# Eight of sixteen weight subtractions moved from VectorE to GpSimd in an attention and mixture-of-experts kernel

## What was changed

GpSimd does the subtraction of the even chunks, in a helper `wide_left` that is called at four places of its round; VectorE keeps the odd chunks. The semaphore that counted the subtractions becomes a pair, one for each engine, and every wait on it follows.

```diff
--- before.py
+++ after.py
@@ -255,7 +255,8 @@
         s_stage_wide = [sem(f"s_stage_wide{n}") for n in range(STAGES)]
         s_stage_narrow = [sem(f"s_stage_narrow{n}") for n in range(NARROW_STAGES)]
         s_minus = sem("s_minus")
-        s_left_ps, s_lo = sem("s_left_ps"), sem("s_lo")
+        s_left_ps = sem("s_left_ps")
+        s_lo = [sem("s_lo_pool"), sem("s_lo_dve")]
         s_mid, s_last_ps, s_last = sem("s_mid"), sem("s_last_ps"), sem("s_last")
         s_down = [sem(f"s_down{n}") for n in range(DOWN_SLOTS)]
         s_down_used = sem("s_down_used")
@@ -353,7 +354,7 @@
                 wait(sp, s_last_ps, c - NARROW_STAGES + 1)
                 sp.dma_start(stage_narrow[c % NARROW_STAGES], gate_up[c, :, WIDE:]
                              ).then_inc(s_stage_narrow[c % NARROW_STAGES], 16)
-                wait(sp, s_lo, c - STAGES + 1)
+                wait(sp, s_lo[c % 2], (c - STAGES) // 2 + 1)
                 sp.dma_start(stage_wide[c % STAGES], gate_up[c, :, 0:WIDE]).then_inc(s_stage_wide[c % STAGES], 16)
 
             load_x(0)
@@ -410,7 +411,8 @@
                         load_weights(c + STAGES)
                     if p == 0 and i == FIRST_ROUND:
                         sp.wait_ge(s_last, WEIGHT_CHUNKS)
-                        sp.wait_ge(s_lo, WEIGHT_CHUNKS)
+                        for half_ in s_lo:
+                            sp.wait_ge(half_, WEIGHT_CHUNKS // 2)
                     if p % 3 == 0 and p < 9 and runs_tiles(m):
                         if p < 6:
                             load_rows(m, p // 3 + 2, chosen(0, par, p // 3 + 2))
@@ -550,8 +552,19 @@
                         in_=pad_row[:, :], in_offset=None,
                         bounds_check=last_row, oob_is_err=False).then_inc(s_pad_sent, 16)
 
+            def wide_left(i, lo, hi):
+
+                for p in range(lo, hi):
+                    c = weight_chunk(i, p, 1)
+                    if c is not None and c % 2 == 0:
+                        pool.wait_ge(s_stage_wide[c % STAGES], 16 * (c // STAGES + 1))
+                        pool.wait_ge(s_hi, 2 * c + 2)
+                        pool.tensor_tensor(gu_wide[:, 2 * c + 1, :], stage_wide[c % STAGES],
+                                           gu_wide[:, 2 * c, :].bitcast(fp32), ALU.subtract).then_inc(s_lo[0], 1)
+
             def round_(i, par, m, pair):
                 tiles = runs_tiles(m)
+                wide_left(i, 0, 1)
                 if tiles and not (isinstance(m, int) and m == 0):
                     send_back(m - 1, 2)
                 if last_round(i):
@@ -559,6 +572,7 @@
                     send_padding()
                 if has(i, 2):
                     root(1, i - 2)
+                wide_left(i, 1, 5)
                 if tiles and not (isinstance(m, int) and m == 0):
                     send_back(m - 1, 3)
                 if has(i, 2):
@@ -571,8 +585,10 @@
                 if tiles:
                     send_back(m, 0)
                     send_back(m, 1)
+                wide_left(i, 5, 10)
                 if has(i, -1):
                     root(0, i + 1)
+                wide_left(i, 10, 12)
             rounds(pool, round_)
 
             def group_(m, tiles):
@@ -971,7 +987,8 @@
                 tiles = runs_tiles(m)
                 if isinstance(m, int) and m == 0:
                     pe.wait_ge(s_last, WEIGHT_CHUNKS)
-                    pe.wait_ge(s_lo, WEIGHT_CHUNKS)
+                    for half_ in s_lo:
+                        pe.wait_ge(half_, WEIGHT_CHUNKS // 2)
                     pe.wait_ge(s_sel, 2)
                     rows_transposed(0, 0)
                 for p in range(12):
@@ -1394,11 +1411,11 @@
 
 
                     c = weight_chunk(i, p, 1)
-                    if c is not None:
+                    if c is not None and c % 2:
                         dve.wait_ge(s_stage_wide[c % STAGES], 16 * (c // STAGES + 1))
                         dve.wait_ge(s_hi, 2 * c + 2)
                         dve.tensor_tensor(gu_wide[:, 2 * c + 1, :], stage_wide[c % STAGES],
-                                          gu_wide[:, 2 * c, :].bitcast(fp32), ALU.subtract).then_inc(s_lo, 1)
+                                          gu_wide[:, 2 * c, :].bitcast(fp32), ALU.subtract).then_inc(s_lo[1], 1)
                     if tiles:
                         multiply(m, n, k)
                         if k == 0:
```

## The program it belongs to

```python
def attn(base, Wq, bq, Wk, bk, Wv, bv, Wo, bo):       # 2 heads of 128
    q, k, v = relu(base @ Wq.T + bq), relu(base @ Wk.T + bk), relu(base @ Wv.T + bv)
    scores = einsum('bhqd,bhkd->bhqk', q, k) * scale
    y = einsum('bhqk,bhkd->bhqd', softmax(scores), v)
    return relu(y @ Wo.T + bo)

def ffn(x, router_w, gate_w, up_w, down_w):           # 8 experts, best 2 per token
    xf = x.reshape(-1, 256)
    top_v, top_i = top_k(xf @ router_w.T, 2)
    probs = softmax(top_v)
    combine = sum(one_hot(top_i, 8) * probs[..., None], axis=1)
    g = einsum('th,efh->etf', xf, gate_w)             # f is 688, h is 256
    u = einsum('th,efh->etf', xf, up_w)
    y = einsum('etf,ehf->eth', silu(g) * u, down_w)
    return einsum('te,eth->th', combine, y)

x = base                                              # 16 x 256 x 256, bf16
x = x + layernorm(attn(layernorm(x), ...))
x = x + layernorm(ffn(layernorm(x), ...))             # f32
```

## Baseline

| | before |
|---|---|
| profiled execution, own time | 696.48 us |
| its span | 694.7 us |
| PE busy | 572.5 us (82%) |
| DVE busy | 419.6 us (60%) |
| ACT busy | 402.5 us (58%) |
| POOL busy | 276.4 us (40%) |
| wide subtractions, DVE (L1400) | 16, 1216 to 1226 ns each, from 15.5 to 102.6 us |
| square roots, POOL (L480) | 48, median 718 ns, largest 1618 ns |

### One profiled run, no edit

The page is one execution under the profiler, slowest core; times in us unless marked ns, Lnnn a source line. Parts: engine busy times, 40 slices in busy tenths (PEclk is TensorE's granted clock), DMA queues, the critical chain, the costliest instruction groups (busy, mean ns, idle before and its releaser), DMA issues. The chain is left out here.

```text
span 694.7 us, 14561 instructions
## 1 busy us (share of the span) xinstructions
PE 572.5 (82%) x3454; PEld 437.5 (63%) x3454; DVE 419.6 (60%) x1988; ACT 402.5 (58%) x1123; POOL 276.4 (40%) x338
## 2 busy tenths in 40 slices
PE   4766673899999999999999999999879999999200
PEld 2433332677778787777777777777657888887200
DVE  3899987778786776868677776845421222222170
ACT  5787763667575766756575666646434444444181
POOL 3012353154454535455353534445363332223271
PEclk9987975799999999999999999999999999999755
DMA  4554663466666666656666666656556767776595
GB/s 149 167 147 127 212 215 123 119 156 156 150 162 150 146 168 156 165 136 164 155 147 158 157 145 153 164 138 158 136 144 157 159 165 160 166 158 153 150 264 108
DMA packets 78143, 108.74 MB, mean 157 GB/s; under 512 B 9568, under 2 KB 43488, under 8 KB 78064
## 3 DMA queue, kind: packets, MB, share of 16 engines
q1 hardware_dynamic: 60000, 85.24, 41.9%
q0 software_dynamic: 18064, 22.56, 19.8%
HBM read 80.89 MB, written 26.88 MB: 155 GB/s over the span
## 5 line engine op out<-in xcount | busy, mean ns | idle before, releaser
L808 PE MATMUL bank<-arena 128*128 128x256 f32 (+1 forms) x852 | 224.6, 386 | 0.9 <-ACT arena L627 0.9
L787 PE MATMUL bank<-gu_wide,xT_buf 128*128 x568 | 176.8, 433 | 1.1 <-ACT xT_buf L622 0.6
L1313 DVE TENSOR_TENSOR arena<-arena,bank 128x256 f32<-128x256 f32 (+1 forms) x213 | 82.3, 387 | 144.2 <-ACT arena L616 143.0
L616 ACT ACTIVATE arena<-bank 128x256 f32<-128x256 f32 (+1 forms) x213 | 77.3, 363 | 155.9 <-PE bank L787 155.8
L808 PEld LDWEIGHTS bank<-arena 128*128 128x128 f32 (+1 forms) x852 | 146.0, 191 | 15.5 <-issue 2.1
L539 POOL DMA_INDIRECT expert_sum<-y_buf,meta x71 | 112.0, 1577 | 19.2 <-issue 10.6
L787 PEld LDWEIGHTS bank<-gu_wide,xT_buf 128*128 128x128 f32 x568 | 103.5, 192 | 18.3 <-issue 1.8
L480 POOL TENSOR_TENSOR ln_std<-ln_var,half 128x2 bf16<-128x2 bf16 x48 | 38.9, 810 | 168.1 <-DVE ln_var L1037 81.9
L627 ACT ACTIVATE arena<-bank 128x128 f32<-128x128 f32 (+1 forms) x426 | 94.1, 277 | 2.4 <-PE bank L796 2.4
L796 PE MATMUL bank<-identf,arena 128*128 128x128 f32 (+1 forms) x426 | 81.8, 274 | 14.1 <-DVE arena L1313 14.1
L516 POOL TENSOR_TENSOR pace<-half 128x1 bf16<-128x1 bf16 x87 | 18.5, 213 | 182.2 <-ACT y_buf L637 139.6
(11 more groups left out here) (193 smaller groups left out, 893.4 us busy)
## 6 DMA issues: line engine op xcount, KB each, us to landing
arena<-in_down_dram SPq DMA_DIRECT2D x213, 256.0 KB, 2.8
arena<-in_gate_up_dram SPq DMA_DIRECT2D x16, 512.0 KB, 3.6
tile_rows<-dispatched SPq DMA_DIRECT2D x71, 65.0 KB, 2.2
work<-in_base_dram SPq DMA_DIRECT2D x32, 128.0 KB, 2.6
out_dram<-work POOLq DMA_DIRECT2D x16, 256.0 KB
expert_sum<-y_buf SPq DMA_DIRECT2D x16, 256.0 KB, 3.5
gu_narrow<-expert_sum SPq DMA_DIRECT2D x8, 512.0 KB, 7.2
out_dram<-gu_narrow POOLq DMA_DIRECT2D x8, 512.0 KB, 7.6
```

The source lines that it names most:

```text
L616: act.activation(gated[k], ps_gu[k][:, 0:w], ACT.Silu).then_inc(s_gated, 1)
L787: last = pe.matmul(ps_gu[k][:, 0:w], x[:, n % 2, q // parts], weights.rearrange("p a n -> p (a n)"), start=(q == 0), stop=(q == CHUNKS * p ...
L808: last = pe.matmul(ps_out, hT[0:size, K % 2, q, :], down_w[0:size, K % DOWN_SLOTS, q * DIM:(q + 1) * DIM], start=(k == 0 and q == 0), stop ...
L1313: dve.tensor_tensor(gated[k], gated[k], ps_gu[k][:, w:2 * w], ALU.mult).then_inc(s_h, 1)
```

## Timing with the edit

Slower: a run takes 0.73% more time than it did.

The changed kernel took 702.89 us (median of 4 runs, 701.13 to 703.66), the kernel before beside it 697.54 us (4 runs). The ratio is 1.0073, with a 95% interval from 1.0052 to 1.0093: slower by 0.5 to 0.9%. The forecast was 695.7 us.

A forecast was written before the change was run, and what follows sets the result against it. VectorE was taken to set the pace until about 120 us. A gain of 6.4 us, less 1.5 for a late square root and 2.8 for engines disturbing each other, saved about 2.1 us: 695.7 us, range 692.0 to 700.5.

The forecast's parts named there:

- VectorE sets the pace up to 120 us: Six rounds without expert tiles: VectorE busy 17.11 of 18.00 us between 54 and 72 us; gains there move the end.
- the eight removed subtractions: Eight subtractions of 1.22 us taken off VectorE, 9.8 us, of which 6.4 us was counted as saved.
- the share of 65%: Part of the 9.8 us counted as gain, as one subtraction lies in the startup and other engines' latencies fill gaps.
- One GpSimd subtraction at 2.1 us: Estimated from a GpSimd fill of 512 columns in 0.515 us; eight make 17 us, for which GpSimd has idle time.
- the square root behind the chunk in round 3: GpSimd's root for the next batch, behind the subtraction, would end at about 76.1 us, costing 1.5 us.
- The cost of the two engines disturbing each other: Each GpSimd subtraction was taken to hold up VectorE by 0.35 us on average, 2.8 us in all.
- The only sign read for it: A GpSimd row transfer took 1.90 us beside a VectorE subtraction, where the one before took 0.97.
- The other way: Two-input GpSimd operations shut VectorE out, eight times about 1.5 us, 12 us lost; about 701 us; slower by over 0.2%: 0.28.
- the late root: The 1.5 us loss forecast in round 3 from GpSimd's square root standing behind the subtraction.

## Afterwards

### Why the prediction was wrong

The main cause: while GpSimd ran a subtraction of 2.34 us, VectorE's bf16 scalings and two-input additions stood still until it ended (two scalings that had begun 0.1 us ahead of it went through), and so VectorE paid on average 1.26 us for each subtraction of 1.22 us that it was relieved of. In the trace of the changed kernel the instructions that met the eight GpSimd subtractions were 10.1 us longer, and that is more than the 6.4 us that the missing ones gave. With only eight columns on GpSimd, in the same places and with the same waits, the kernel took 689.3 us; with all 1,024 it took 702.9; before the change 697.2 to 697.5. The kernels with fewer columns leave out a part of the subtraction, and TensorE's work is as long.

- That VectorE sets the pace up to 120 us and that a gain or loss there moves the end: right. The first expert tile started at 126.7 us instead of 122.7, and behind it both executions took 572 us.
- That the eight removed subtractions, 9.8 us, would give 6.4 us: right. They gave about 6.4 us in the trace of the changed kernel, and the first tile came 6.0 us earlier with eight columns on GpSimd. That the number came out so exactly is luck, since the share of 65% was a guess. The rest went where VectorE waits anyway: for ScalarE's exponential at 23 us, for ScalarE at 35 us, for the router logits of TensorE at 98 us.
- One GpSimd subtraction at 2.1 us: 2.34 measured, near enough.
- That the square root behind the chunk in round 3 would be late by 1.5 us: wrong. VectorE was held up at the addition in front of the variance until GpSimd had finished, so GpSimd was free again when the variance came. VectorE waited 0.86 us for the root, as before (0.87).
- The cost of the two engines disturbing each other, set at 0.35 us for each subtraction, 2.8 us in all: this is the step that failed. It was 1.26 us each, 10.1 in all. The only sign read for it was a row transfer of GpSimd that took 1.90 instead of 0.97 us beside a VectorE subtraction. It was 0.93 us longer, and only 1.06 us of it lay beside that subtraction: nearly a full wait. It was taken as a mild slowing, and the price was set without a row.
- The other way, that a two-input operation on GpSimd shuts VectorE out for most of its length: named, and right in its mechanism. It set 1.5 us for each, where 1.26 was measured, and came to about 701 us with an unpriced part hidden in gaps. The same sum with 10.1 in place of 2.8, and without the late root, gives 697.8 - 6.4 + 10.1 = 701.5 us. The range ended at 700.5 us and so left out the time of this way itself.

The trace of the kernel before had a clearer sign. Four square roots of GpSimd took 1.60 to 1.62 us instead of 0.72, and each began while VectorE ran one of its subtractions. One of them:

```profile
78.93 1.22 DVE L1400 TENSOR_TENSOR gu_wide<-arena,gu_wide 128x1024 fp32r<-128x1024 f32 x1
...
79.10 1.60 POOL L480 TENSOR_TENSOR ln_std<-ln_var,half 128x2 bf16<-128x2 bf16 x1 [4.55 <-DVE ln_var L1037]
```

The subtraction ended at 80.15 us and the root at 80.70, 0.55 us later, which is less than the 0.72 us of a whole root. So the root got hardly anywhere beside it: already before the change a two-input operation of VectorE kept one of GpSimd out almost wholly.

The hold has a sharp form. A two-column addition that takes 0.16 us took 2.77 and ended with the GpSimd instruction. Cut into four pieces of 0.72 us, the subtraction let one VectorE instruction through behind each piece, and the kernel took the same 702.89 us. With 512 columns (1.26 us each) it took 693.8 us. When VectorE did all sixteen subtractions as well, it took 707.5 us, 10.3 more than the kernel before: the loss does not depend on the work that was moved. Reductions were not touched: a reduction of 1,024 columns took 1.22 us in the middle of a GpSimd subtraction.

The Trainium skill, page "SBUF — State Buffer", section "Who interferes with whom", states this: VectorE in its faster two-port modes contends with GpSimd for a shared port pair, and whichever issues first keeps it for its whole instruction; VectorE's operations with two inputs in SBUF contend with a GpSimd instruction that reads SBUF; a reduction never contends. The traces agree for the subtraction on what is held: 2.77 us against 0.16 for an addition of two inputs, 1.22 us unchanged for a reduction. On who goes first they agree in part. Where the subtraction of VectorE began 0.04 us ahead, that of GpSimd took 3.39 us instead of 2.34; but the addition of 2.77 us also began ahead by its record, by 0.39 us, and was held. For a one-input multiplication on GpSimd the hold for the whole instruction does not appear: three VectorE operations of 0.27 to 0.29 us ran inside its 2.80 us.

### What to carry to other kernels

Work like this, moved from VectorE to GpSimd, is no relief where VectorE is the busy engine and runs bf16 scalings or two-input operations: here it saved 6.4 us of the 9.8 us taken off, and cost 10.1. A single VectorE instruction was held by up to 2.6 us, a little more than the whole GpSimd subtraction. It cost next to nothing only where VectorE was in a reduction or waited for another engine, as for one of the eight chunks (0.1 us). Before such a move, look in the trace for GpSimd instructions that are longer than their kin beside a VectorE one. If they are longer by nearly all of the time that the two overlap, price the move as a full wait in the other direction too.

### What was not expected of the hardware

- A multiplication of 128 x 1024 f32 by a constant took GpSimd 2.79 us, more than the subtraction of two such inputs (2.34 us). A fill of the same size took 0.95 us.
- The subtraction costs GpSimd 0.72 us at 256 columns, 1.26 at 512 and 2.34 at 1,024; VectorE takes 1.22 us for 1,024.
- A fill on GpSimd, which reads nothing, held up VectorE's bf16 scalings too: four of them took 1.54 us instead of 0.87.
- The span behind the first tile was not the same in all kernels, though the edits change nothing there but which part of the weights TensorE reads: 569.3 us with 512 columns, 571.0 with the fill, 572.3 with eight columns, 572.4 in the changed kernel, one trace each. Runs of one kernel spread as well, by 6.1 us with 512 columns. So medians and tile starts differ by some us: 5.4 against 4.0 for the change, 7.9 against 6.0 for eight columns. The cause is open.
